# Copies for the query operands of two cross-attentions on ACT instead of DVE, in a four-layer attention and expert stack on eight cores

## The chip, the cores and the metric

The kernel runs on the eight cores of one Trainium2 chip. A core has five engines: PE (matrix multiply, results go to PSUM), DVE (vector), ACT (activation functions and copies), POOL (element-wise work on SBUF) and SP, which only issues transfers here. Each engine works through its own list of instructions in the written order and waits on semaphores for the others. The cores don't talk to each other: cores 2b and 2b + 1 both carry all 256 rows of sequence b through three layers, and each finishes its own 128 rows in the last one. The metric is the device time in microseconds of the slowest core.

## The reference

`x` is 4 sequences of 256 rows by 128; `ctx` is 4 by 512 by 128. Each of four layers adds a cross-attention of 16 heads (head size 8) over `ctx`, then an expert network:

```
x = x + xattn_l(layernorm(x), ctx)
x = x + ffn_l(layernorm(x))

q = split_heads(x @ Wq + bq);  k = split_heads(ctx @ Wk + bk);  v = split_heads(ctx @ Wv + bv)
scores = einsum('bhqd,bhkd->bhqk', q, k) / sqrt(8)      # masked, by layer
out = einsum('bhqk,bhkd->bhqd', softmax(scores), v)
xattn = merge_heads(out) @ Wo + bo
```

Layer 1 swaps the roles in its signature, but queries are again the 256 rows, under the mask `key // 4 <= row`. Layer 2 adds a mask of -inf per row and key. `ffn_0` to `ffn_2` are eight experts weighted by a top-2 gate (all eight are computed); `ffn_3` holds a convolution, a self-attention and eight experts of hidden size 512.

## The kernel before

**Tiles.** A core keeps its 256 rows as two tiles t = 0, 1 of 128 rows (X, XN, XNT). Keys stand in KOPS, head pair by head pair, in a form in which one matmul over 96 rows of bf16 parts gives scores of near fp32 accuracy; QOP is its partner for the queries. Five further rows of QOP hold minus the row maxima.

**The steps of one attention a, tile t**, by the names of the planner; each is a function of the same place in the code:

- query: `turn` (PE, transpose of XN), `kept` (copy PSUM to XNT, 128x128), `project` (PE), `high` (copy PSUM to QPARTS with the bias, to bf16, 128x128), `cut` (DVE: QREST, QPARTS, QPARTS, L765 to L769), and, for g = 0, 1, `place` (PE, 12 matmuls, L564) and `placed` (copy PSUM to QOP, 128x512). `placed` 1 has to be done before any score.
- maxima: for 16 heads `scores` (PE, 128x512, L581, in banks 2 and 3 in turn) and `maxima` (DVE, L783, or L780 with a mask).
- weights: for four groups g of four heads `parts` (POOL), `shift` (PE transpose, L599), `shifted` (ACT, L719); for eight head pairs p `scores_t` (PE, L626, in layer 2 with the mask's L622) and `exps` (ACT, 128x1024, L733). `scores_t` p needs `shifted` p // 2.
- sums: per group `sums` (PE, L649, after both its `exps`), `summed` (ACT copy to OT, L715), `rows` (PE, L665), `divide` (DVE, L789 and L792).
- end: `cols` (PE), `c_kept` (ACT, CT, L738), `out` (PE, L675), `added` (DVE, L800), norm (`out_stats`, `out_root`, `out_scale`), `warm` (PE, matmuls without a reader).

The four copies `kept`, `high`, `placed` 0 and `placed` 1 come out of `attention_copies`, which builds the same functions for either engine; on DVE they show at L813, on ACT at L715. `summed` is always on ACT.

**The blocks.** The program is a chain of blocks with a barrier between. `first_attention` makes attention 0. Then `experts(l)` for l = 0, 1, 2 runs the network of layer l over tile 0 and then tile 1 and mixes in the end of attention l (tile 1) and the start of attention l + 1: its tile 0 lies between the two expert passes and inside the second one, the exponentials of its tile 0 and the query of its tile 1 behind the second pass. So in `experts(1)` the maxima of attention 2, tile 0, stand between the instructions of the second pass. A pass is 8 experts, each of 3 chunks in layer 1 (2 in layer 2): `up` (PE, L1427), `act` (ACT, HG, L1370), `h` (DVE, H, L1328), `down` (PE, L1441), and per expert `weigh` (DVE, L1313). `table` is a load of ACT's function table, since Exp and Gelu or Silu don't share one.

**What sets the order.** `Steps` is a list scheduler that runs when the program is built. It has a cost for each step and engine and a latency, and gives each engine the step that can begin first, ties by the longest way to the end. Costs of the copies are 0.16, 0.25 and 0.57 on ACT and 0.16, 0.20 and 0.60 on DVE. What comes out is a fixed list per engine. The functions below add the steps of the query (`query_steps`, the lines the change touches), of the sums and so on:

Of the kernel before, what the change touches and what calls it, by code (L numbers as in the profile page):

```python
# [117 lines left out]
class Steps:  # L118
# [5 lines left out]
    def add(self, step, *after, us=None, engine=None):  # L124

        engine = engine or next(e for e, names in ENGINES.items() if step[1] in names)
        self.tasks[step] = (engine, ENGINES[engine][step[1]] if us is None else us, [x for x in after if x in self.tasks])
# [62 lines left out]
def build(nc, d, out):  # L190
    ctx = ExitStack()
    with ctx:
# [256 lines left out]
        def query_steps(steps, a, t, before=None):  # L449

            add = steps.add
            first = ("f", "inputs_there")
            if a:
                add((a, "stats", t), ("f", "weigh", NE * (t + 1) - 1))
                add((a, "root", t), (a, "stats", t))
                add((a, "scale", t), (a, "root", t))
                first = (a, "scale", t)


            copies = "dve" if a else "act"  # L460
            add((a, "turn", t), first, *([(*before, HEADS - 1)] if before else []))
            for name, after in (("kept", "turn"), ("project", "kept"), ("high", "project"), ("cut", "high")):
                add((a, name, t), (a, after, t), engine=copies if name in ("kept", "high") else None)
            for g in range(2):
                add((a, "place", t, g), (a, "cut", t), (a, "placed", t, g - 1))
                add((a, "placed", t, g), (a, "place", t, g), engine=copies)
# [382 lines left out]
        def first_attention():  # L849
# [4 lines left out]
            for t in range(NT):  # L854
                query_steps(steps, a, t)
# [156 lines left out]
        def experts(l, before):  # L1012
# [108 lines left out]
            if prep:  # L1121
                score_steps(steps, l, 1, range(LEADS[l], HEADS))
                sum_steps(steps, l, 1, ups, NE, None, [("f", "v_kept"), ("f", "second", 0)])
                query_steps(steps, prep, 0, (l, "maxima", 1))
                score_steps(steps, prep, 0, range(HEADS))
                expert_steps(1)
                if l == 0:
                    steps.add(("f", "unseen"), ("f", "exponentials", 1))
                sum_steps(steps, prep, 0, 2 * ups, 2 * NE, (l, "added", 1), [("f", "second", 1)])
                query_steps(steps, prep, 1, (prep, "maxima", 0))  # L1130
                score_steps(steps, prep, 1, range(HEADS if l == 2 else LEADS[prep]))
                if l == 2:
                    sum_steps(steps, prep, 1)
# [659 lines left out]
```

## Time and profile before

| | us |
|---|---|
| median of 3 runs (lowest, highest) | 372.14 (371.83, 384.49) |
| profiled execution, span of the slowest core (5) | 386.6 |
| the same execution, spans of cores 2 and 3 | 368.4, 368.9 |
| busy on the slowest core: PE, DVE, ACT, POOL | 322.4, 215.7, 189.3, 72.4 |
| L733, 64 exponentials on ACT | 61.6, idle before them 20.8 |
| L783 and L780, maxima on DVE | 51.8 and 21.0 (layer 2's 32) |

The span is from the first to the last instruction of a core; the program's time has about 4 us around it. In this execution most cores show a granted TensorE clock of 0.85 to 0.88 and a span over 383 us, as the slowest of the three runs does (384.49); cores 2 and 3 show a higher clock and a span that fits the median. The rows below are therefore of core 2. Rows of the timeline give start, length, engine, line, operation, written tile, read tiles, and in brackets how long the engine had been idle and what released it.

### The profile page before, as it was taken

Reading aid. Unit: us, or ns where it says so; the run is one execution under the profiler, and the core shown is the slowest. Engines: PE = TensorE matmul, PEld = TensorE weight load, DVE = VectorE, ACT = ScalarE, POOL = GpSimd, SP = SyncE. Lnnn points to the kernel's source line nnn. Section 1 sums busy time; section 2 is a strip of 40 time slices with the busy share of each in tenths; the row PEclk is TensorE's granted clock in tenths of the full one; section 3 lists DMA queues with packets and bytes.
Section 4 is the critical chain, followed back from the end, with each engine's and each line's share of the span. In section 5 each row is a group of like instructions: output and inputs, shape, how many; then the busy total and the mean of one; then the engine's idle time right before and its main releaser. Section 6 shows DMA issues by size and latency. Waiting matters only on the chain. (4 is left out here: it accounts for less than half of the span.)

```text
span 386.6 us, 8778 instructions; the slowest of 8 cores (368.4 to 386.6 us)
## 1 busy us (share of the span) xinstructions
PE 322.4 (83%) x3278; PEld 248.5 (64%) x3278; DVE 215.7 (56%) x677; ACT 189.3 (49%) x400; POOL 72.4 (19%) x160
## 2 busy tenths in 40 slices
PE   3616857999799989999899997999799987598695
PEld 2512536977398847978599663876478745385494
DVE  8605755364963576473876346671599492243322
ACT  2221635788167616368134633447336746167263
POOL 9600006010270105000110101501040010001200
PEclk9999985999878888888888888888899999889999
DMA  3169700110048201100035200120027300000000
GB/s 90 54 162 341 216 13 28 64 35 2 3 108 261 98 2 42 66 18 3 2 104 147 80 2 0 55 68 4 2 78 239 122 2 2 2 0 2 3 0 8
DMA packets 12084, 24.41 MB, mean 63 GB/s; under 512 B 1817, under 2 KB 7434, under 8 KB 11914
## 3 DMA queue, kind: packets, MB, share of 16 engines
q1 hardware_dynamic: 12042, 23.85, 20.2%
q8 instruction: 27, 0.44, 0.5%
q14 instruction: 15, 0.12, 0.1%
HBM read 22.10 MB, written 1.64 MB: 61 GB/s over the span
## 5 line engine op out<-in xcount | busy, mean ns | idle before, releaser
L733 ACT ACTIVATE PT<-PS 128x1024 f32<-128x1024 f32 (+1 forms) x64 | 61.6, 983 | 20.8 <-PE PS L626 17.5
L1441 PE MATMUL PS<-W,H 128*128 128x128 f32 (+1 forms) x352 | 70.4, 301 | 0.1
L581 PE MATMUL PS<-KOPS,QOP 128*128 128x512 bf16 x128 | 51.0, 427 | 19.4 <-issue 9.3
L1427 PE MATMUL PS<-XNT,W 128*128 128x128 f32 (+1 forms) x384 | 64.5, 303 | 1.5 <-DVE H L1328 0.8
L783 DVE TENSOR_REDUCE NM<-PS 128x1 f32<-128x512 f32 x80 | 51.8, 683 | 21.2 <-PE PS L581 20.7
L1441 PEld LDWEIGHTS PS<-W,H 128*128 128x128 f32 (+1 forms) x352 | 58.4, 215 | 1.7 <-DVE X L1313 0.3
L1427 PEld LDWEIGHTS PS<-XNT,W 128*128 128x128 f32 (+1 forms) x384 | 56.4, 210 | 4.1 <-ACT XNT L1355 1.9
L626 PE MATMUL PS<-QOP,KOPS 128*128 128x128 bf16 (+3 forms) x512 | 43.9, 226 | 2.2 <-ACT QOP L719 1.0
L626 PEld LDWEIGHTS PS<-QOP,KOPS 128*128 128x128 bf16 x512 | 36.0, 103 | 14.0 <-issue 8.3
L1364 ACT ACTIVATE H<-PS,C 128x128 f32<-128x128 f32 x96 | 35.1, 367 | 18.0 <-PE PS L1427 10.9
L1370 ACT ACTIVATE HG<-PS 128x128 f32<-128x128 f32 (+1 forms) x80 | 22.0, 277 | 37.6 <-PE PS L1427 33.4
L649 PE MATMUL PS<-PT,V 128*32 128x128 f32 (+1 forms) x1024 | 36.0, 285 | 1.8 <-ACT OT L715 0.9
L293 POOL TENSOR_TENSOR RSTD<-VE,MINUS_HALF 128x1 f32<-128x1 f32 x20 | 10.9, 552 | 140.2 <-DVE VE L288 139.9
L581 PEld LDWEIGHTS PS<-KOPS,QOP 128*128 128x128 bf16 x128 | 12.3, 102 | 37.6 <-DVE NM L783 14.5
L437 POOL CAST HL<-NM 128x4 bf16<-128x4 f32 x36 | 7.1, 197 | 137.7 <-DVE NM L783 90.9
L649 PEld LDWEIGHTS PS<-PT,V 128*32 128x32 f32 x1024 | 27.7, 115 | 6.2 <-ACT PT L733 2.7
L1328 DVE TENSOR_TENSOR H<-PS,HG 128x128 f32<-128x128 f32 (+1 forms) x80 | 22.1, 285 | 12.2 <-ACT HG L1370 11.7
L1427 PE MATMUL PS<-XE,W 128*128 128x128 f32 x128 | 27.9, 316 | 0.3 <-DVE XE L1223 0.3
L1313 DVE SCALAR_TENSOR_TENSOR X<-PS,GA,X 128x128 f32<-128x128 f32 x48 | 16.8, 349 | 20.4 <-PE PS L1441 19.3
L1427 PEld LDWEIGHTS PS<-XE,W 128*128 128x128 f32 x128 | 22.8, 228 | 2.3 <-DVE XE L1223 1.9
L780 DVE CUSTOM_DVE_ANT_0 SEEN<-PS,NEG 128x512 f32<-128x512 f32 x32 | 21.0, 687 | 2.2 <-PE PS L581 2.2
L564 PE MATMUL PS<-QPARTS,PLACE_Q 128*128 128x128 bf16 x192 | 16.6, 251 | 5.6 <-DVE QPARTS L767 3.1
(208 smaller groups left out, 431.8 us busy)
## 6 DMA issues: line engine op xcount, KB each, us to landing
W<-in_we SPq DMA_DIRECT2D x16, 512.0 KB, 7.8
W<-in_we SPq DMA_DIRECT2D x8, 544.0 KB, 5.0
W<-in_we SPq DMA_DIRECT2D x8, 384.0 KB
k_parts<-KPARTS SPq DMA_DIRECT2D x12, 128.0 KB, 1.8
KOPS<-k_parts SPq DMA_DIRECT2D x8, 192.0 KB
KOPS<-k_parts SPq DMA_DIRECT2D x8, 128.0 KB
WA<-in_wattn SPq DMA_DIRECT2D x1, 1024.0 KB
R<-in_rows SPq DMA_DIRECT2D x1, 648.0 KB
```

The costliest lines, as they stand in the source:

```text
L581: pe.matmul(bank(2 + i % 2), QOP[:, i // 2, t * P:(t + 1) * P], KOPS[:, a % 2, i // 2, i % 2, :], start=True, stop=True).then_inc(s["score ...
L626: ins = pe.matmul(o[:, x:x + P - q0], KOPS[:, a % 2, p, m, k * P:(k + 1) * P], QOP[:, p, t * P + q0:(t + 1) * P], start=(a != 2), stop=Tru ...
L649: ins = pe.matmul(bank(6)[32 * j:32 * j + 32, q0:P], V[:, a % 2, k, 9 * h:9 * h + 32], PT[:, (NP * t + h // 2) % 8, y:y + P - q0], start=( ...
L733: act.activation(filled(PT[:, u % 8, :]), filled(PS[u % 2 * 2][:, :]), ACT.Exp, scale=SCALE)\
L780: dve.tensor_tensor_reduce(SEEN[:, c % 2, :], x, NEG2[:, t, :] if a == 2 else NEGC[:, :], 1.0, NEG * 4, ALU.add, ALU.max, m).then_inc(s["m ...
L783: dve.tensor_reduce(m, x, AX.X, ALU.max).then_inc(s["maxed"], 1)
L1313: dve.scalar_tensor_tensor(rows_out[:, t, :], bank(4 + r % 2)[:, 0:P], GA[6][:, t, e:e + 1], rows_out[:, t, :], ALU.mult, ALU.add).then_in ...
L1328: dve.tensor_tensor(H[0:z, n % 4, :], bank(UPS[n % 3])[0:z, P:2 * P], HG[0:z, n % 2, :], ALU.mult).then_inc(f["h_made"], 1)
L1364: act.activation(H[:, n % 4, :], bank(UPS[n % 3])[:, 0:P], ACT.Relu if final else ACT.Gelu, bias=col(f"b1_{l}", nch * rounds[r][1] + c)).t ...
L1370: act.activation(HG[0:z, n % 2, :], bank(UPS[n % 3])[0:z, 0:P], ACT.Gelu if l == 1 else ACT.Silu).then_inc(f["acted"], 1)
L1427: ins = pe.matmul(bank(UPS[u % 3])[0:z, i * P:(i + 1) * P], W[:, e, w:w + z], x, start=True, stop=True)
L1441: pe.matmul(bank(4 + r % 2)[:, 0:P], H[0:z, u % 4, :], W[0:z, e, down0 + c * P:down0 + (c + 1) * P], start=(c == 0), stop=(c == nch - 1)). ...
```

## The change

Which engine makes the four query copies is chosen per attention. Before: ACT in attention 0, DVE in 1, 2 and 3. After: DVE in attention 1 alone.

```diff
--- before.py
+++ after.py
@@ -457,7 +457,7 @@
                 first = (a, "scale", t)
 
 
-            copies = "dve" if a else "act"
+            copies = "dve" if a == 1 else "act"
             add((a, "turn", t), first, *([(*before, HEADS - 1)] if before else []))
             for name, after in (("kept", "turn"), ("project", "kept"), ("high", "project"), ("cut", "high")):
                 add((a, name, t), (a, after, t), engine=copies if name in ("kept", "high") else None)
```

Since the scheduler works with engines and costs, the lists of `experts(1)` and `experts(2)` change beyond the 16 copies. All matmuls stay, as do the transfers and SP's list.

ACT in `experts(1)`, from the end of attention 1's exponentials into the second expert pass; the last L715 rows are `summed` (OT). Before:

```order
L1380 ACT_TABLE_LOAD
L1380 ACTIVATE TABLE<-MINUS_HALF 128x1
L715 ACTIVATE OT<-PS 128x128
L738 ACTIVATE CT<-PS,C 128x128
L1355 ACTIVATE XNT<-PS 128x128
L719 ACTIVATE QOP<-PS 5x2x128
L1370 ACTIVATE HG<-PS 128x128 x2
```

and after:

```order
L1380 ACT_TABLE_LOAD
L1380 ACTIVATE TABLE<-MINUS_HALF 128x1
L715 ACTIVATE XNT<-PS 128x128
L715 ACTIVATE OT<-PS 128x128
L715 ACTIVATE QPARTS<-PS,C 128x128
L738 ACTIVATE CT<-PS,C 128x128
L715 ACTIVATE QOP<-PS,IDF 128x4x128 x2
L1355 ACTIVATE XNT<-PS 128x128
L1370 ACTIVATE HG<-PS 128x128 x2
```

The copies of attention 2's tile 0 stand behind the table load, and the first `shifted` (L719) is no longer ahead of the pass; it comes behind the next table load. On PE only two of the 16 `scores` of that tile stand ahead of the first `up` of the pass, where seven stood.

DVE at the end of the same pass (L1328 is `h`, L1313 `weigh`, L780 with its read-out a `maxima`). Before:

```order
L1328 TENSOR_TENSOR H<-PS,HG 128x128 x2
L1328 TENSOR_TENSOR H<-PS,HG 96x128
L1313 SCALAR_TENSOR_TENSOR X<-PS,GA,X 128x128
L1328 TENSOR_TENSOR H<-PS,HG 128x128 x2
L1313 SCALAR_TENSOR_TENSOR X<-PS,GA,X 128x128
L1328 TENSOR_TENSOR H<-PS,HG 96x128
L780 ISA SEEN,NM<-PS,NEG 128x512
L780 ISA NM 128x1
```

and after:

```order
L1328 TENSOR_TENSOR H<-PS,HG 96x128
L780 ISA SEEN,NM<-PS,NEG 128x512
L780 ISA NM 128x1
L1313 SCALAR_TENSOR_TENSOR X<-PS,GA,X 128x128
L1328 TENSOR_TENSOR H<-PS,HG 128x128
L780 ISA SEEN,NM<-PS,NEG 128x512
L780 ISA NM 128x1
L1328 TENSOR_TENSOR H<-PS,HG 128x128
L1313 SCALAR_TENSOR_TENSOR X<-PS,GA,X 128x128
L780 ISA SEEN,NM<-PS,NEG 128x512
L780 ISA NM 128x1
L1328 TENSOR_TENSOR H<-PS,HG 96x128
```

Three maxima now stand between the last `h` steps of the pass, where none stood.

PE behind that pass, in tile 0 of attention 2 (L622 and L626 with one PS number are one `scores_t`, L649 is `sums`, L545 and L549 are `turn` and `project` of tile 1). Before, where the first `sums` stands:

```order
L599 MATMUL PS3<-IDB,HL 5x128 x2
L545 MATMUL PS1<-IDF,XN 128x128
L622 MATMUL PS2<-NEG2T,IDB 128x512
L626 MATMUL PS2<-QOP,KOPS 128x128 x4
L622 MATMUL PS2<-NEG2T,IDB 128x512
L626 MATMUL PS2<-QOP,KOPS 128x128 x4
L549 MATMUL PS1<-XNT,WA 128x128
L622 MATMUL PS0<-NEG2T,IDB 128x512
L626 MATMUL PS0<-QOP,KOPS 128x128 x4
L622 MATMUL PS0<-NEG2T,IDB 128x512
L626 MATMUL PS0<-QOP,KOPS 128x128 x4
L649 MATMUL PS3<-PT,V 32x128 x16
```

and after:

```order
L649 MATMUL PS3<-PT,V 32x128 x16
L622 MATMUL PS0<-NEG2T,IDB 128x512
L626 MATMUL PS0<-QOP,KOPS 128x128 x4
L622 MATMUL PS0<-NEG2T,IDB 128x512
L626 MATMUL PS0<-QOP,KOPS 128x128 x4
L622 MATMUL PS2<-NEG2T,IDB 128x512
L626 MATMUL PS2<-QOP,KOPS 128x128 x4
L622 MATMUL PS2<-NEG2T,IDB 128x512
L626 MATMUL PS2<-QOP,KOPS 128x128 x4
L545 MATMUL PS1<-IDF,XN 128x128
L599 MATMUL PS3<-IDB,HL 5x128 x2
L649 MATMUL PS3<-PT,V 32x128 x16
```

Before, six `scores_t` are listed ahead of the first `sums`; after, two are, and then each `sums` has two behind it.

## Rows read from the trace of the kernel before

**Rows 1.** Cores: span of core 2 and its mean granted TensorE clock.

```profile
core 2: 368.4 us, clock 0.934
```

**Rows 2.** Stretches, core 2: length; busy us of PE, PEld, DVE, ACT, POOL; clock; DMA.

```profile
181.60:198.80 17.20, 17.09 (x147) 16.85 (x150) 13.88 (x58) 6.85 (x25) 2.50 (x6) 1.00 0.43 120
198.80:213.80 15.00, 14.16 (x217) 10.26 (x215) 6.70 (x20) 11.26 (x15) 1.33 (x4) 1.00 0.25 77
213.80:222.20 8.40, 6.61 (x58) 2.86 (x51) 7.20 (x28) 0.92 (x3) 0.00 (x0) 0.93 0.01 2
222.20:227.80 5.60, 4.72 (x16) 3.23 (x16) 2.16 (x12) 3.18 (x6) 1.97 (x6) 0.50 0.00 0
276.80:290.60 13.80, 12.95 (x238) 10.45 (x238) 8.41 (x24) 11.21 (x17) 1.75 (x6) 1.00 0.54 180
290.60:314.00 23.40, 17.06 (x229) 10.60 (x230) 13.85 (x37) 11.29 (x19) 2.70 (x10) 1.00 0.01 1
```

**Rows 3.** Copies by line, core 2: count, ns min/median/max, first and last start.

```profile
L813 DVE TENSOR_SCALAR QOP<-PS,IDF x12: 749/751/752, 93.2 to 289.3; 128x512 bf16<-128x512 f32 x12
L813 DVE COPY XNT<-PS x6: 290/291/292, 88.1 to 283.3; 128x128 f32<-128x128 f32 x6
L813 DVE TENSOR_SCALAR QPARTS<-PS,C x6: 341/350/352, 90.2 to 284.8; 128x128 bf16<-128x128 f32 x6
...
L715 ACT ACTIVATE QOP<-PS,IDF x4: 681/688/688, 17.4 to 22.1; 128x512 bf16<-128x512 f32 x4
L715 ACT ACTIVATE XNT<-PS x2: 277/277/277, 10.6 to 10.8; 128x128 f32<-128x128 f32 x2
L715 ACT ACTIVATE QPARTS<-PS,C x2: 368/368/368, 11.7 to 12.2; 128x128 bf16<-128x128 f32 x2
```

**Rows 4.** Timeline, core 2, DVE, ACT, PE: start, length, engine, tiles, idle ahead.

```profile
170.63 0.35 DVE L813 TENSOR_SCALAR QPARTS<-PS,C 128x128 bf16<-128x128 f32 x1 [1.99 <-PE PS L549]
...
174.49 0.20 ACT L1380 ACTIVATE TABLE<-MINUS_HALF 128x1 f32<-128x1 f32 x1
...
176.55 0.38 PE L581 MATMUL PS<-KOPS,QOP 128*128 128x512 bf16 x1 [0.85 <-DVE QOP L813]
...
181.14 0.28 ACT L1355 ACTIVATE XNT<-PS 128x128 f32<-128x128 f32 x1 [3.69 <-PE PS L1405]
```

**Rows 5.** Timeline, core 2: two maxima in a row on DVE, two scores on PE.

```profile
214.60 0.69 DVE L780 CUSTOM_DVE_ANT_0 SEEN<-PS,NEG 128x512 f32<-128x512 f32 x1
215.22 0.68 DVE L780 CUSTOM_DVE_ANT_0 SEEN<-PS,NEG 128x512 f32<-128x512 f32 x1
...
215.92 0.59 PE L581 MATMUL PS<-KOPS,QOP 128*128 128x512 bf16 x2
```

**Rows 6.** Timeline, core 2, ACT, from the Exp table load in layer 1.

```profile
198.81 1.28 ACT L1380 ACT_TABLE_LOAD   x1
...
200.32 0.38 ACT L719 ACTIVATE QOP<-PS 5x256 bf16<-5x256 bf16 x1
...
200.81 1.02 ACT L733 ACTIVATE PT<-PS 128x1024 f32<-128x1024 f32 x1
...
202.66 1.94 ACT L733 ACTIVATE PT<-PS 128x1024 f32<-128x1024 f32 x2 [0.42 <-PE PS L626]
```

**Rows 7.** Timeline, core 2, PE: scores_t, sums, scores_t, first score of tile 1.

```profile
199.72 0.39 PE L622 MATMUL PS<-NEG2T,IDB 128*128 128x512 bf16 x1
...
206.67 1.08 PE L649 MATMUL PS<-PT,V 128*32 128x128 f32 x32
...
207.69 0.39 PE L622 MATMUL PS<-NEG2T,IDB 128*128 128x512 bf16 x1
...
214.28 0.38 PE L581 MATMUL PS<-KOPS,QOP 128*128 128x512 bf16 x1
```

**Rows 8.** Timeline, core 2, PE, layer 3: output projection, first score of tile 1.

```profile
260.01 0.46 PE L675 MATMUL PS<-WA,CT 128*128 128x128 f32 x2 [0.55 <-ACT CT L738]
...
290.59 0.38 PE L581 MATMUL PS<-KOPS,QOP 128*128 128x512 bf16 x1 [0.16 <-DVE ON L792]
```

## The prediction

> **What bounds the kernel now.** I read the cores first, then the stretches of one core, then its timeline engine by engine. The profiled execution lies, on the slowest core, at a span of 386.6 us, above the median of the runs (372.14 us). Core 2 spans 368.4 us [rows 1], which leaves 3.7 us around the span if I set it beside the median. All my times are of core 2, and the sum is made as a difference against that 368.4 us; I add the difference to the median unscaled.
>
> No engine bounds the whole of it. The reader should see three kinds of stretch [rows 2]. In the second expert pass of layer 1 (181.6 to 198.8) PE is busy 17.09 of 17.20 us and DVE 13.88: PE is the bound and DVE has 3.3 us to spare. In the first half of layer 2's attention (198.8 to 213.8) PE is busy 14.16 of 15.00 us, ACT 11.26, DVE only 6.70. So DVE, which the change relieves, is the idlest of the three there, and ACT, which it loads, is the one that paces the exponentials. Behind it (213.8 to 222.2) DVE is busy 7.20 of 8.40: eight maxima in a row, which no copy delays. Layer 3 repeats this at 276.8 to 290.6 with ACT at 11.21 of 13.80.
>
> **The copies themselves.** Four query tiles change sides (layers 2 and 3, two tiles each), 16 instructions. On DVE a tile costs 0.291 + 0.350 + 2 x 0.751 = 2.14 us, on ACT, where layer 0 shows the very same forms, 0.277 + 0.368 + 2 x 0.688 = 2.02 us [rows 3]. That is 0.12 us less per tile and 0.5 us in all, if every copy were on the path. I count it inside the chains below. The rows give the QOP copy 63 ns in ACT's favour. The Trainium skill ("VectorE: DVE Perf Modes", section on the TRN2 errata) puts a PSUM-to-SBUF operation at 172 cycles plus the elements on ScalarE and 120 plus the elements on VectorE, at their own clocks; an estimate from that page is 88 ns for this form, and 0.8 us where the rows say 0.5. Either is small beside what the order does.
>
> **What the order does.** Both engines take their work strictly as listed, and the planner lists it anew. Three places count.
>
> *Tile 0 of layer 2, 170 to 181 us.* Before, DVE copied while ACT still made layer 1's exponentials: the QPARTS copy ran at 170.63, the first score at 176.55, 5.9 us behind it [rows 4]. Now "kept" stands behind ACT's table load, which ends at 174.69 [rows 4], so "kept" is done at 175.0 and "high", behind the projection, at about 175.9. Cut, two placings and two placed copies of 0.69 follow, with two warm steps between. Worked out step by step that is some 4.4 us, since layer 1's sums no longer lie between them: first score at about 180.3, 3.7 us later than before. At the old pace of 5.9 us it would be 181.4. That delay alone costs little, as what ends this stretch is layer 1's tail: "summed", divide, CT, projection, residual, norm. Without a placing in front of its last sum on PE and without maxima in front of its norm on DVE that tail is up to 0.8 us sooner; but PE's transpose for the experts stands behind the first score. Its XNT copy starts at about 180.75 against 181.14 [rows 4]. Gain 0.4 (bounds: 0.8 gained, 0.7 lost if the first score came at 181.4).
>
> *The expert pass.* The delay comes back here. Ahead of it stood seven score steps, now two. By the order, DVE has ten maxima between the first and the last H of the pass, where it had six. Four more scores cost PE at least 4 x 0.21 = 0.9 us, since PE has no room there; four maxima cost DVE 4 x 0.62 = 2.5 us [rows 5], against 3.3 us to spare [rows 2]. All four fall among the last seven chunks. PE is the bound and a maximum in front of an H makes it hiccup, so I take 1.1, near the lower end.
>
> *The exponentials of layer 2's tile 0.* This is the main term. Before, the first shift was copied before the pass, and PE could have scores ready when the Exp table was in: table load at 198.81, first exponential 2.00 us later at 200.81 [rows 6]. Now that shift (0.38) is first in line behind the table, and scores_t starts behind it: 1.50 + 0.41 + 0.05, then 1.09 from scores_t to its exponential (199.72 to 200.81) [rows 6, 7]. The first exponential is at +3.05. Further, PE's list had six scores_t steps ahead of the first sum; now each sum over a head group stands in front of the next two scores_t. A sum waits for its own two exponentials, so PE and ACT no longer overlap across head groups. Two exponentials take 1.94; between one two and the next lie 0.05 + 1.02 (sum, 206.67 to 207.69) + 1.09 = 2.15 us [rows 7], and 0.27 more where the projection of tile 1 stands. In that gap lie nearly all of tile 1's copies on ACT (0.28, 0.37, 0.69), hidden; they cost 1.3 us if the gap weren't there. The twos end, from the start of the table load, at 5.2, 9.3, 13.6 and 17.7 us. The last placed copy stands behind all eight (18.4), and the first score of tile 1 follows at 18.5. Before it came at 214.28, 15.5 us after the table load. That is 3.0 us later. In the tail behind it two divides are already done and a copy of sums is a little later; I take 0.15 back. Term: 2.85. Lower bound 1.0 (only the first shift in front, everything else as PE-bound as before), upper bound 2.85 + 1.3 = 4.2 (the copies not hidden after all).
>
> *Layer 3.* Tile 0: the table load again delays "high" (it stands behind it), but the place step waits for PE's sums anyway, and layer 2's tail is rid of a DVE copy in front of its last divide (0.75, of which the divide waited about 0.4). The output projection at 260.01 comes 0.4 to 0.6 sooner, the experts 0.4 [rows 8]. Tile 1: ACT is the bound there, and gets 2.02 us more in 13.8. Five exponentials lie between the first copy and the last; kept, high and the shift between them push the sixth back 0.65, placed the eighth 1.25. The first score comes about 0.7 later than 290.59 [rows 8]; 0.3 of it returns since the divides are no longer between the maxima, 0.2 goes on a later order of exponentials. Together -0.4 + 0.7 - 0.3 + 0.2 = +0.2 (bounds -0.4 and +1.2).
>
> **Sum.** -0.4 + 1.1 + 2.85 + 0.2 = +3.75 us. On 372.14 that is 375.9 us, 1% slower. Bounds together: -0.8 + 0.9 + 1.0 - 0.4 = +0.7, and 0.7 + 2.5 + 4.2 + 1.2 = +8.6.
>
> **The rivals.**
> A, not slower. DVE is what the maxima need, and the change takes 8.6 us of copies from it. If the maxima behind tile 1 really set the end of each half (7.20 of 8.40 us busy [rows 2]), and PE's new list runs as dense as the old one, only the copies' price is left: 372.1 - 0.5 = 371.6. It decides if the gap between head groups on ACT stays well below 1 us, like the 0.42 us ahead of 202.66 [rows 6]. Against it stands that DVE has no copy in that stretch of maxima and is idle ahead of it [rows 2].
> B, slower by more. The four late maxima each stall the H chain for their whole length and the copies on ACT are not hidden: the upper bounds of the second and third term beside the middle of the others, 372.1 - 0.4 + 2.5 + 4.2 + 0.2 = 378.6, or 380.7 with every upper bound. It decides if DVE, not PE, is the engine without idle time in the last third of the pass.
> C, the clock. Granted clock is 1.00 through 198.8 to 213.8, with PE busy 94% of it, and 0.50, that is 1.2 GHz of 2.4, at 222.2 to 227.8, behind a tail in which PE mostly waited [rows 2]. With gaps between head groups PE is busy about 75%. If the clock fell for half of the stretch, some 7 us of PE work would take twice as long: 375.9 + 7 = 383. Against it, 290.6 to 314.0 has PE at 73% and still 1.00 [rows 2]. The Trainium skill ("TensorE: Matmul & The Clock Gate", its table for kernels) ties the half clock to pauses of PE; by that rule the short gaps here leave it at full speed, and the forecast stands. This trace agrees.
> D, the change does nothing: excluded, since the instructions do move to ACT.
>
> **Chances.** The forecast's own case (373.5 to 378.5) 0.72, A 0.13 (a tenth of it faster by over 2%), B 0.11 (half of it over 379.6, where the other bounds join in), C 0.04. The range 372.6 to 379.2 leaves out the outer parts of A, B and C. Within 2%, about what a measurement of this kernel tells from no change, lie 0.90; slower by over 2% 0.09; faster 0.01.
>
> **What would show it.** In the changed profile: ACT's XNT copy at the start of the second pass of layer 1 some 0.4 us sooner; the pass, from it to the table load, 1 us longer; the first exponential 3.0 and not 2.0 us behind the table load; gaps of 2 us on ACT between the exponentials of one head group and the next, each ended by PE L626 and each following a sum L649; the last QOP copy on ACT 18 us behind the table load. In layer 3 the experts 0.4 us sooner relative to their block, and the first score of tile 1 about 0.3 later in the block. I am wrong if the head groups overlap, if the maxima stretch the pass by 2 us or more, or if the granted clock drops between 200 and 220 us.

## The result and the profile after

The changed kernel takes 376.43 us (median of 8 runs, 375.43 to 377.9), the kernel before 372.2 us on the same chip: a ratio of 1.0108, with a 95% interval of 1.0079 to 1.0136. That is 4.2 us or 1.1% slower, well told from nothing, and within the 2% that were set as "the same". The profiled execution took 377.86 us; its slowest core is core 4.

The cores of the changed kernel, span and mean granted clock:

```profile
core 0: 372.2 us, clock 0.945
core 2: 370.6 us, clock 0.921
core 4: 376.1 us, clock 0.927
```

From its page, the groups of the exponentials and of one form of the maxima (busy time, mean ns, idle time ahead):

```profile
L733 ACT ACTIVATE PT<-PS 128x1024 f32<-128x1024 f32 (+1 forms) x64 | 61.0, 985 | 16.5 <-PE PS L626 13.9
L780 DVE CUSTOM_DVE_ANT_0 SEEN<-PS,NEG 128x512 f32<-128x512 f32 x32 | 21.2, 687 | 2.8 <-PE PS L581 2.6
```

The stretches of core 2 that answer to [rows 2]. They are cut at the same work: the second pass of layer 1, layer 2's exponentials, the maxima behind them, the start of the experts, and the maxima of layer 3. The columns are those of [rows 2]: length; busy us of PE, PEld (PE's weight loads), DVE, ACT and POOL, each with the number of instructions; granted clock; DMA:

```profile
179.60:197.40 17.80, 17.80 (x150) 17.08 (x150) 15.38 (x64) 6.61 (x24) 2.45 (x6) 1.00 0.40 123
197.40:216.00 18.60, 16.07 (x225) 11.27 (x224) 6.34 (x24) 13.37 (x22) 1.78 (x6) 1.00 0.17 56
216.00:223.50 7.50, 5.52 (x49) 2.43 (x48) 6.66 (x25) 0.64 (x2) 0.00 (x0) 1.00 0.00 0
223.50:229.00 5.50, 3.63 (x14) 2.84 (x15) 2.15 (x10) 3.13 (x6) 2.48 (x7) 0.76 0.07 23
291.60:316.00 24.40, 18.56 (x231) 10.61 (x229) 13.96 (x37) 11.11 (x18) 2.55 (x10) 0.91 0.01 1
```

The pass is denser (PE 17.80 of 17.80 us, DVE 15.38; between its first and last H it has four maxima more, as its list says), and the exponentials are thinner: 18.6 us where [rows 2] has 15.0, with PE busy 16.07 of them. Where that comes from is in the timeline of ScalarE and TensorE, core 2. [rows 6] and [rows 7] are its counterparts. In this and the later timelines the rows in between are left out:

```profile
197.42 1.28 ACT L1380 ACT_TABLE_LOAD   x1
198.93 0.38 ACT L719 ACTIVATE QOP<-PS 5x256 bf16<-5x256 bf16 x1
200.45 2.12 ACT L733 ACTIVATE PT<-PS 128x1024 f32<-128x1024 f32 x2 [1.14 <-PE PS L626]
202.62 1.08 PE L649 MATMUL PS<-PT,V 128*32 128x128 f32 x32 [0.59 <-ACT PT L733]
203.63 0.39 PE L622 MATMUL PS<-NEG2T,IDB 128*128 128x512 bf16 x1
204.72 1.94 ACT L733 ACTIVATE PT<-PS 128x1024 f32<-128x1024 f32 x2 [0.68 <-PE PS L626]
206.71 1.08 PE L649 MATMUL PS<-PT,V 128*32 128x128 f32 x32 [0.83 <-ACT PT L733]
209.13 1.94 ACT L733 ACTIVATE PT<-PS 128x1024 f32<-128x1024 f32 x2 [0.51 <-PE PS L626]
213.22 1.94 ACT L733 ACTIVATE PT<-PS 128x1024 f32<-128x1024 f32 x2 [1.04 <-PE PS L626]
215.04 0.69 ACT L715 ACTIVATE QOP<-PS,IDF 128x512 bf16<-128x512 f32 x1
215.79 0.39 PE L581 MATMUL PS<-KOPS,QOP 128*128 128x512 bf16 x1
```

The two engines take turns. PE's sum (L649) waits for the pair of exponentials of its own head group, the next score steps (L622) stand behind the sum, and the next pair on ACT waits for them (L626). From the end of one pair (202.57) to the next (204.72) lie 2.15 us, then 2.47, then 2.15. The first exponential is 3.03 us behind the table load, the first score of tile 1 18.37 us.

**A ruler.** On all eight cores of the changed kernel the same stretch has the same length within 0.02 us in the first four columns below, while the time ahead of them differs by 3.9 us from core to core. So single stretches tell more than whole times do. The kernels of the rows below are those of the experiments. In the tables they run between starts of ScalarE rows: A, from the Exp table load of layer 1's tile 1 to the next table load. B, to the CT copy of that tile (L738). C, over the second expert pass to the next Exp table load. D, to the CT copy of layer 2's tile 0. E, from the table load behind the exponentials of layer 2's tile 1 to that tile's CT copy. F, from there over layer 2's second expert pass to layer 3's Exp table load. G, from that load to the CT copy of layer 3's tile 1. Cores at full granted clock:

| us | core | A | B | C | D | E | F | G |
|---|---|---|---|---|---|---|---|---|
| before | 2 | 12.25 | 3.88 | 21.73 | 21.26 | 5.66 | 17.56 | 34.20 |
| after | 2 | 12.02 | 3.23 | 22.32 | 23.74 | 4.91 | 17.64 | 35.33 |
| layer 2 only | 2 | 12.02 | 3.24 | 22.32 | 23.74 | 5.67 | 17.56 | 34.21 |
| layer 3 only | 2 | 12.26 | 3.88 | 21.73 | 21.26 | 4.90 | 17.65 | 35.06 |
| old lists, copies on ACT | 3 | 12.45 | 4.51 | 21.74 | 21.26 | 6.42 | 17.56 | 34.32 |
| new lists, copies on DVE | 2 | 12.02 | 3.23 | 22.47 | 23.97 | 5.34 | 17.82 | 35.12 |
| shift first, sums later | 2 | 12.02 | 3.23 | 23.07 | 23.48 | 4.90 | 17.65 | 35.22 |
| layer 3's tile 0 only | 2 | 12.25 | 3.88 | 21.74 | 21.25 | 4.91 | 17.64 | 34.20 |

In most executions of the later kernels, the one before included, most cores were held at a granted clock of about 0.81 in A to D, so these kernels are read on such cores ("held" below), and only against others like them:

| us, clock held | core | A | B | C | D |
|---|---|---|---|---|---|
| before | 0 | 13.23 | 4.69 | 24.99 | 23.74 |
| after, run again | 0 | 12.85 | 3.49 | 26.08 | 25.97 |
| shift first | 0 | 12.85 | 3.48 | 26.93 | 24.96 |
| sums later | 0 | 12.85 | 3.49 | 26.08 | 28.21 |
| both | 0 | 12.86 | 3.49 | 26.93 | 27.20 |
| new front, old tail | 2 | 12.85 | 3.48 | 26.07 | 24.36 |

### The profile page after: what moved, and what is told of

It reads as the page before. It is cut to its first block and busy times, and to the rows that moved or that the text cites. A ratio compares the mean times of both kernels' runs of the same rounds, so it can differ in the third digit from the quotient of the medians.

```text
span 376.1 us, 8778 instructions; the slowest of 8 cores (370.1 to 376.1 us)
## 1 busy us (share of the span) xinstructions
PE 305.6 (81%) x3278; PEld 234.8 (62%) x3278; DVE 206.2 (55%) x661; ACT 194.8 (52%) x416; POOL 72.6 (19%) x160
## 5 line engine op out<-in xcount | busy, mean ns | idle before, releaser
L1441 PE MATMUL PS<-W,H 128*128 128x128 f32 (+1 forms) x352 | 65.9, 283 | 0.8 <-DVE X L1313 0.6
L581 PE MATMUL PS<-KOPS,QOP 128*128 128x512 bf16 x128 | 48.4, 402 | 21.6 <-issue 10.4
L1427 PE MATMUL PS<-XNT,W 128*128 128x128 f32 (+1 forms) x384 | 61.7, 292 | 1.4 <-ACT XNT L1355 1.1
L1427 PEld LDWEIGHTS PS<-XNT,W 128*128 128x128 f32 (+1 forms) x384 | 53.5, 201 | 3.7 <-ACT XNT L1355 1.9
L1441 PEld LDWEIGHTS PS<-W,H 128*128 128x128 f32 (+1 forms) x352 | 53.7, 196 | 3.0 <-DVE X L1313 1.4
L626 PE MATMUL PS<-QOP,KOPS 128*128 128x128 bf16 (+3 forms) x512 | 41.5, 219 | 2.3 <-ACT QOP L719 1.4
L626 PEld LDWEIGHTS PS<-QOP,KOPS 128*128 128x128 bf16 x512 | 33.9, 99 | 13.3 <-ACT QOP L719 4.6
L649 PE MATMUL PS<-PT,V 128*32 128x128 f32 (+1 forms) x1024 | 33.5, 271 | 4.0 <-ACT PT L733 2.9
L649 PEld LDWEIGHTS PS<-PT,V 128*32 128x32 f32 x1024 | 25.7, 109 | 8.5 <-ACT PT L733 5.2
L1328 DVE TENSOR_TENSOR H<-PS,HG 128x128 f32<-128x128 f32 (+1 forms) x80 | 21.8, 284 | 10.5 <-ACT HG L1370 8.6
L1427 PE MATMUL PS<-XE,W 128*128 128x128 f32 x128 | 25.3, 291 | 0.3 <-DVE XE L1223 0.3
L1313 DVE SCALAR_TENSOR_TENSOR X<-PS,GA,X 128x128 f32<-128x128 f32 x48 | 16.9, 351 | 13.9 <-PE PS L1441 12.7
L789 DVE RECIPROCAL RC<-PS 128x4 f32<-128x4 f32 x32 | 5.8, 180 | 33.2 <-PE PS L665 33.2
L780 DVE CUSTOM_DVE_ANT_0 SEEN<-PS,NEG 128x512 f32<-128x512 f32 x32 | 21.2, 687 | 2.8 <-PE PS L581 2.6
L719 ACT ACTIVATE QOP<-PS 5x256 bf16<-5x256 bf16 x32 | 12.1, 377 | 19.4 <-PE PS L599 18.7
```

Of the source, the lines that this page charges most:

```text
L581: pe.matmul(bank(2 + i % 2), QOP[:, i // 2, t * P:(t + 1) * P], KOPS[:, a % 2, i // 2, i % 2, :], start=True, stop=True).then_inc(s["score ...
L626: ins = pe.matmul(o[:, x:x + P - q0], KOPS[:, a % 2, p, m, k * P:(k + 1) * P], QOP[:, p, t * P + q0:(t + 1) * P], start=(a != 2), stop=Tru ...
L649: ins = pe.matmul(bank(6)[32 * j:32 * j + 32, q0:P], V[:, a % 2, k, 9 * h:9 * h + 32], PT[:, (NP * t + h // 2) % 8, y:y + P - q0], start=( ...
L780: dve.tensor_tensor_reduce(SEEN[:, c % 2, :], x, NEG2[:, t, :] if a == 2 else NEGC[:, :], 1.0, NEG * 4, ALU.add, ALU.max, m).then_inc(s["m ...
L1313: dve.scalar_tensor_tensor(rows_out[:, t, :], bank(4 + r % 2)[:, 0:P], GA[6][:, t, e:e + 1], rows_out[:, t, :], ALU.mult, ALU.add).then_in ...
L1328: dve.tensor_tensor(H[0:z, n % 4, :], bank(UPS[n % 3])[0:z, P:2 * P], HG[0:z, n % 2, :], ALU.mult).then_inc(f["h_made"], 1)
```

## The experiments

**1. One layer alone.** Theory: nearly all of the loss is layer 2's. Rival: it comes copy by copy, half in each layer.

```diff
-            copies = "dve" if a == 1 else "act"
+            copies = "dve" if a in (1, 3) else "act"    # layer 2 only
+            copies = "dve" if a in (1, 2) else "act"    # layer 3 only
```

> Only the eight copies of layer 2 run on ScalarE; those of layer 3 stay on VectorE. Theory (nearly the whole loss lies in layer 2, by the lists that the planner writes for it): 3.1 to 3.5 us over the kernel before, so 375.3 to 375.7 us, with the stretch from the Exp table load to the last exponential pair of layer 2's tile 0 and its division about 2.5 to 2.7 us longer than before. Rival (the loss comes by and by, as much in layer 3 as in layer 2, eight copies each): about half of 4.2 us, 374.3 us.

> Only the eight copies of layer 3 run on ScalarE; those of layer 2 stay on VectorE. Theory: 0.2 to 1.2 us over the kernel before, 372.4 to 373.4 us: tile 0 gains 0.4 to 0.7 us ahead of the experts and tile 1 loses 0.6 to 1.6 us. The expert pass of layer 1 and the exponentials of layer 2 take as long as before. Rival (as much in each layer): 374.3 us.

With layer 2 alone the one run with no core held took 375.46 us, and A to D are those of the changed kernel (together +2.20 us over before), E to G those of before. With layer 3 alone it is the other way round: A to D as before, E -0.76, F +0.09, G +0.86, together +0.2 us. By the stretches the two parts add up, and the rival's even halves fall. The whole time of layer 3 alone does not say so: the one run with no core held took 374.86 us, above the 372.4 to 373.4 expected and nearer to the rival's 374.3. In it one core spanned 373.1 us and the other seven 366.9 to 368.7; no trace shows what held up that core, so it stays open.

**2. Order against engine.** The planner decides both: which engine copies, and by that how all other work is listed. These two kernels part them. The copies are planned on one engine, and then moved in the finished list to the other, each at its planned start.

```diff
+        for step in sorted(self.moved, key=begins.get):
+            order[self.tasks[step][0]].remove(step)
+            to = order[self.moved[step]]
+            to.insert(sum(begins[x] <= begins[step] for x in to), step)
...
+            if a >= 2:
+                for step in ((a, "kept", t), (a, "high", t), (a, "placed", t, 0), (a, "placed", t, 1)):
+                    steps.moved[step] = "act"    # on the lists of before; "dve" on the new ones
```

> The planner plans with the copies on VectorE, as before, and writes the same lists for all other work; only then are the sixteen copies put into ScalarE's list, each at the time that was planned for it. Theory (the loss is the other order of scores, maxima, shifts and sums, not the engine on which the copies run): 371.4 to 372.7 us, no slower than the kernel before; the exponentials of layer 2's tile 0 have their gaps of before (first exponential 2.0 us behind the Exp table load, last step of them 15 to 16 us behind it). Rival (the copies themselves get in the way of ScalarE's exponentials): 375 to 376.5 us, as the changed kernel.

> The other way round: the lists of the changed kernel for all work, and then the sixteen copies moved back to VectorE, each at the time that was planned for it. Theory (the order is the loss): 375.8 to 377.3 us, about as the changed kernel, with its late first exponential (3.0 us behind the table load) and its gaps of about 2 us at the sums. Rival (the copies on ScalarE are the loss): 372 to 373 us.

In stretch D the answer is plain. With the old lists all four copies of tile 1 (XNT, QPARTS and two of QOP) sit among ACT's exponentials and D is 21.26 us, that of before to 0.01. With the new lists and the copies on DVE it is 23.97. This is ACT on core 3 with the old lists (line numbers are 10 higher, so L743 is the exponential, L725 the copy, L729 the shift):

```profile
197.86 1.28 ACT L1390 ACT_TABLE_LOAD   x1
199.85 1.03 ACT L743 ACTIVATE PT<-PS 128x1024 f32<-128x1024 f32 x1
203.80 0.28 ACT L725 ACTIVATE XNT<-PS 128x128 f32<-128x128 f32 x1 [0.15 <-PE PS L555]
205.59 0.36 ACT L725 ACTIVATE QPARTS<-PS,C 128x128 bf16<-128x128 f32 x1
205.85 1.03 ACT L743 ACTIVATE PT<-PS 128x1024 f32<-128x1024 f32 x1
208.75 0.68 ACT L725 ACTIVATE QOP<-PS,IDF 128x512 bf16<-128x512 f32 x1
209.37 1.02 ACT L743 ACTIVATE PT<-PS 128x1024 f32<-128x1024 f32 x1
212.29 0.68 ACT L725 ACTIVATE QOP<-PS,IDF 128x512 bf16<-128x512 f32 x1
219.12 0.37 ACT L748 ACTIVATE CT<-PS,C 128x128 f32<-128x128 f32 x1 [3.61 <-PE PS L680]
```

and this with the new lists and the copies on DVE, core 2. The same four pairs stand there with nothing between them but the copies of sums and shifts, and still wait for PE:

```profile
199.13 2.12 ACT L743 ACTIVATE PT<-PS 128x1024 f32<-128x1024 f32 x2 [1.14 <-PE PS L636]
203.40 1.94 ACT L743 ACTIVATE PT<-PS 128x1024 f32<-128x1024 f32 x2 [0.68 <-PE PS L636]
207.81 1.94 ACT L743 ACTIVATE PT<-PS 128x1024 f32<-128x1024 f32 x2 [0.99 <-PE PS L636]
211.91 1.94 ACT L743 ACTIVATE PT<-PS 128x1024 f32<-128x1024 f32 x2 [1.75 <-PE PS L636]
```

The whole time of the first kernel was expected to be that of before. It was not: its median was 390.59 us beside 388.23 for the kernel before, nearly all with cores held. A + B is 16.96 us against 16.13, and E 6.42 against 5.66, 1.6 us more in all. The copies of the tile 0's were free on DVE there and are not on ACT, core 3:

```profile
171.61 1.28 ACT L1390 ACT_TABLE_LOAD   x1
173.01 0.67 ACT L725 ACTIVATE QOP<-PS,IDF 128x512 bf16<-128x512 f32 x1
173.59 0.27 ACT L725 ACTIVATE OT<-PS 128x128 f32<-128x128 f32 x1
174.62 0.69 ACT L725 ACTIVATE QOP<-PS,IDF 128x512 bf16<-128x512 f32 x1 [0.77 <-PE PS L574]
176.12 0.37 ACT L748 ACTIVATE CT<-PS,C 128x128 f32<-128x128 f32 x1 [0.81 <-PE PS L680]
```

A placed copy that DVE made at once waits here behind the table load, and the first scores stand behind it on PE, ahead of the tail of layer 1. The new lists put PE's placings behind the last transpose of that tail (L670), and B drops to 3.23, whoever copies. So "order" explains D, and "order and engine must fit" explains A, B and E. The second kernel took 374.48, 374.49 and 377.24 us in its runs with no core held; two of the three are under the 375.8 to 377.3 expected. Its A to G sum to 119.97 us, 0.8 over the changed kernel's 119.19, so the whole times don't follow the stretches here.

**3. Which part of the order.** Two moves on the changed kernel's lists, each alone and both together.

```diff
+                put("act", (2, "shifted", 0, 0), ("f", "act", ups * 2 - 1))      # shift first
+                for g in range(3):                                               # sums later
+                    put("pe", (2, "sums", 0, g), (2, "scores_t", 0, 2 * g + 3))
+                    put("act", (2, "summed", 0, g), (2, "exps", 0, 2 * g + 3))
+                    put("act", (2, "shifted", 0, g + 1), (2, "exps", 0, 2 * g))
```

> The changed kernel, with one copy on ScalarE moved: the copy of the first shifts of layer 2's tile 0 stands ahead of the Exp table load again, as in the kernel before, and not behind it. Theory (the late first exponential is this copy): the table load is put off by at most 0.4 us, the first exponential comes 2.0 to 2.4 us behind the load where the changed kernel has 3.03, and the stretch from the Exp table load to tile 0's last copy is 0.6 to 1.0 us shorter than 23.75 us. Rival (the first scores behind the expert pass are late for another reason, the two maxima that stand there): the stretch stays within 0.2 us of 23.75.

> The changed kernel, with the group sums of layer 2's tile 0 moved back: TensorE does the sums of group g only after the scores of step 2g+3, ScalarE copies them behind the exponential 2g+3, and copies the shifts of the next group one exponential earlier. Theory (each sum that TensorE does ahead of the next two score steps starves the exponentials by about a microsecond and a half per group, where the kernel before has a gap once): the stretch from the Exp table load to tile 0's last copy is 1.3 to 2.2 us shorter than 23.75 us. Rival (the copies of tile 1 between the exponentials are what opens the gaps): 23.4 to 23.8 us.

> Both moves at once (first shifts ahead of the table load, sums later); all sixteen copies stay on ScalarE. Theory: the stretch from the Exp table load to tile 0's last copy comes back to 21.2 to 21.8 us (21.26 in the kernel before, 23.75 in the changed one), and the kernel takes 373.7 to 374.6 us. Rival (ScalarE is simply full with eight more copies): no shorter than 22.9 us, and the kernel 375.5 us or more.

> The changed kernel once more, as the yardstick of this chip for the two below: 12.02, 3.23, 22.32 and 23.75 us for the four stretches from the Exp table load of layer 1's tile 1 over the next table load, the last attention copy and the next Exp table load to the last copy of layer 2's tile 0, on cores whose clock is not held down.

> The same kernel as in the run of the first shifts' copy ahead of the table load, whose cores were all held at a lower clock. There the stretch from the Exp table load to tile 0's last copy was 24.96 us, and 27.20 us with the sums moved later as well. Theory: beside the changed kernel of this call it is 0.6 to 1.0 us shorter, and the expert pass ahead of it 0.4 to 0.8 us longer, so that next to nothing is left of it. Rival (the first shifts' copy sets the whole row of exponentials): shorter by 2 us or more.

The shift copy ahead of the table load shortens D by 1.01 us (25.97 to 24.96), as expected, and lengthens C by 0.85, so 0.16 is left; its two profiles gave the same four lengths. The changed kernel, run again, had two cores at full clock too, with the lengths expected of it (12.02, 3.23, 22.32 and 23.75 on core 4). With the sums later D grew, by 2.24 us with the clock held (28.21), where a gain of 1.3 to 2.2 was expected. With both moves it is 27.20 on a held core and 23.48 on core 2 at full clock, where 21.2 to 21.8 were expected: missed. No whole time gained either, all with cores held: 391.94 us (one run) with the shift first, 394.92 (one run) with the sums later, 392.89 with both, beside 389.85 for the kernel before. The rows of core 2 show why both moves bring so little:

```profile
202.50 0.38 PE L622 MATMUL PS<-NEG2T,IDB 128*128 128x512 bf16 x1
203.03 1.08 PE L649 MATMUL PS<-PT,V 128*32 128x128 f32 x32
204.30 0.28 PE L599 MATMUL PS<-IDB,HL 128*5 128x128 bf16 x2
204.62 0.38 ACT L719 ACTIVATE QOP<-PS 5x256 bf16<-5x256 bf16 x1 [1.58 <-PE PS L599]
205.02 1.02 ACT L733 ACTIVATE PT<-PS 128x1024 f32<-128x1024 f32 x1
206.75 0.38 PE L622 MATMUL PS<-NEG2T,IDB 128*128 128x512 bf16 x1
```

I had moved the sum (L649) and ACT's shift copy (L719), but not the shift on PE (L599). It stood behind the sum, ACT's shift copy waited 1.58 us for it with an exponential queued behind, and nothing overlapped. The edit was wrong, not yet the theory.

The 28.21 and 27.20 hold something else as well. In both kernels PE stands still for 1.85 us behind that shift. On four of the six held cores with both moves, and on seven of the eight with the sums later, the granted clock then fell from 0.81 to 0.50 for 3 us or more; on the others it did not. Both moves, core 0 and core 4, the row that ends the pause and the 4.35 us from there:

```profile
221.09 0.55 PE L549 MATMUL PS<-XNT,WA 128*128 128x128 f32 x2 [1.85 <-ACT XNT L715]
221.15:225.50 4.35, 4.35 (x41) 3.12 (x45) 0.87 (x3) 1.39 (x2) 0.00 (x0) 0.57 0.01 4
226.62 0.55 PE L549 MATMUL PS<-XNT,WA 128*128 128x128 f32 x2 [1.85 <-ACT XNT L715]
226.70:231.05 4.35, 4.35 (x64) 3.41 (x65) 0.87 (x3) 1.78 (x4) 0.00 (x0) 0.81 0.01 4
```

D is 27.20 on core 0 and 25.20 on core 4, whose clock also rose to 1.00 for the last 9 us. With the sums later, two cores were both back at 1.00 for the last 8.5 us: the one with the fall has 27.62, the one without 26.33. By that pair some 1.3 us of the 2.24 is the half clock, an estimate, and the rest the order.

The next kernel takes the whole sequence of before from there on.

```diff
+                tails = {"pe": "scores_t00 scores014 scores_t01 scores015 shift02 scores_t02 shift03 turn1 scores_t03 "
+                               "project1 scores_t04 sums00 scores_t05 place10 scores_t06 sums01 scores_t07 place11 sums02 "
...
+                         "act": "shifted01 exps00 shifted02 exps01 exps02 kept1 shifted03 exps03 high1 exps04 summed00 "
+                                "exps05 placed10 exps06 summed01 exps07 placed11 summed02 summed03 c_kept0",
...
+                    order[engine][start:] = tail
```

> The changed kernel up to the end of layer 1's second expert pass (all copies on ScalarE, scores and maxima spread as it has them), and from the first exponential of layer 2's tile 0 on the order of the kernel before on TensorE, VectorE and ScalarE; only the copy of the first shifts still stands behind the table load. Theory (the order of shifts, steps and sums in this stretch is the loss; moving the sums alone failed because the next group's shifts stood behind them on TensorE): from the Exp table load to the last copy of tile 0 21.9 to 22.6 us, where the changed kernel has 23.75 and the one before 21.26. Rival (the two maxima and scores more that the expert pass takes, or the copies between exponentials, drag this stretch whatever its order): 23.2 us or more.

The numbers expected were for a full clock, and all cores were held in this run, so it reads against the second table: D is 24.36 us, 1.61 under the changed kernel's 25.97 and 0.62 over before's 23.74. The theory's 21.9 to 22.6 beside 23.75 was a gain of 1.15 to 1.85, the rival's at most 0.55. A to C are the changed kernel's. Of the 2.23 us that D lost, then, the interleaving of shifts, steps and sums is 1.61, and 0.62 is left with the first shift copy behind the table load; whether that copy makes all of the 0.62 was not tested. The whole time fell less than the stretch did: two runs of 390.9 us, beside 392.19 for the changed kernel run again and 390.18 for the one before, all with cores held. ACT on core 2:

```profile
208.72 1.28 ACT L1400 ACT_TABLE_LOAD   x1
210.23 0.38 ACT L719 ACTIVATE QOP<-PS 5x256 bf16<-5x256 bf16 x1
212.24 1.02 ACT L733 ACTIVATE PT<-PS 128x1024 f32<-128x1024 f32 x1 [0.78 <-PE PS L626]
233.08 0.37 ACT L738 ACTIVATE CT<-PS,C 128x128 f32<-128x128 f32 x1 [3.64 <-PE PS L670]
```

**4. The part that gains.** Only layer 3's tile 0 keeps its copies on ACT.

```diff
-            copies = "dve" if a else "act"
+            copies = "act" if a == 0 or (a == 3 and t == 0) else "dve"
```

> The kernel before, with only the four copies of layer 3's tile 0 on ScalarE. Theory: the passage from layer 2's second expert pass to layer 3 is 0.7 us shorter as in the changed kernel (from the table load to the last attention copy 4.91 us, was 5.66), the rest as before: 371.2 to 371.9 us, a little faster than before. Rival (the loss of the changed kernel in layer 3's own exponentials comes from tile 0's copies too): those take 35.1 to 35.3 us from their table load to the last copy of tile 0, was 34.2, and the kernel 372.2 to 372.6 us.

> The kernel before with only the four copies of layer 3's tile 0 on ScalarE, timed once more against it, since the first timing left an interval of 0.985 to 1.0036. Theory: 0.67 us less than before, all of it between the last Gelu table of layer 2 and layer 3's first scores, and 34.2 us for layer 3's exponentials as before: a ratio of 0.998, which the interval may or may not tell from 1. Rival (the whole gain is given back behind it): ratio 1.000 and the expert pass of layer 2 or tile 0's exponentials longer by 0.7 us.

E is 4.91 us (5.66 before), F 17.64 (17.56), G 34.20 as before: 0.67 us kept, none given back at full clock. On held cores E is 5.0 to 5.2 where the kernel before has 5.7 to 6.0. The first timing gave a ratio of 0.9943 (0.985 to 1.0036), the second 0.9971 (0.9947 to 0.9995). That is faster than the kernel before by about 1 us, measured with most cores held, and just told from nothing. G also shows that layer 3's loss in the changed kernel is tile 1's: it is 35.06 with all eight copies planned on ACT, and 34.20 here.

## Why the prediction held in sum, and where its terms did not

The forecast was 375.9 us and 3.75 us more; measured were 376.43 and 4.2. By stretches of core 2, from starts of ACT's rows, the first two terms below were each too high by about half a microsecond:

- *Start of layer 1's second pass, forecast -0.4.* From the Exp table load to the XNT copy of the experts: 20.19 us before, 19.25 after, so -0.94: -0.23 in A, ahead of the stretch that I had looked at, and -0.71 behind it. The forecast was that the tail would gain 0.8 and give half of it back, as "PE's transpose for the experts stands behind the first score"; that half was mis-sized, hardly any was given back. The tail of layer 1 runs undisturbed once the placings stand behind its last transpose (3.88 to 3.23 in B), and this gain is the order's: it is the same with the copies on DVE.
- *Expert pass, forecast +1.1.* From that XNT copy to the Exp table load: 17.67 to 18.32, +0.65, under the lower bound of 0.9. PE has no idle time in it (17.80 of 17.80), where before it had 0.11 us in the pass [rows 2]. The forecast counted four more scores from the pass's first `up` on; from the XNT copy on they are three, ten where seven stood, as one of the old seven (at 181.38) lies between that copy and the `up`. Three at the forecast's 0.21 are 0.63, which is the term; the hiccups behind the maxima, for which it had added 0.2, are not seen. DVE took its four more maxima in what it had to spare.
- *Exponentials of layer 2's tile 0, forecast +2.85.* To the next block's table load: 24.65 to 27.39, +2.74. The first exponential at +3.03 (forecast 3.05), gaps of 2.15, 2.47 and 2.15 (2.15, 2.42, 2.15), the first score of tile 1 at +18.37 (18.5). The copies on ACT are hidden, as counted; the old lists show that they would be even without the gaps, so the upper bound of 4.2 and rival B had a cost in them that does not exist here. With the new lists the ACT copies are even 0.2 us better than the DVE copies (23.74 against 23.97).
- *Layer 3, forecast +0.2.* E and F -0.67 (forecast -0.4 for tile 0), G +1.13 on core 2 and +0.86 on cores 0 and 4 (forecast +0.6). Cores 0 and 4 keep a granted clock of 1.00 through G; on core 2 it falls to 0.50 some 1.4 us before G ends. Together +0.2 to +0.5. The sum came near, its parts did not. The forecast had 0.7 for copies that push the exponentials and so the first score of tile 1; from the Exp table load to that score are 13.59 us on core 2, where 13.53 were. With the old lists and the copies on ACT, G is 34.32, 0.1 over before; with the new lists and the copies on DVE it is 35.12. So the copies cost about 0.1 and the "later order of exponentials", taken at 0.2, is the price.
- *Left out.* These terms sum to +2.9 us, and 1.3 us of the 4.2 are in none. The forecast let core 2 stand for the kernel, with 3.7 us around its span. But in the runs that list their cores the time is 1.8 us over the span of the slowest core, seldom more (377.86 against 376.1 here), and the slowest is not core 2, whose own span grew by 2.2 us only. Part of the 1.3 is rival C in small. At the start of layer 2's experts two cores stay longer at half clock. The stretches, core 0:

```profile
224.20:228.00 3.80, 3.28 (x13) 2.45 (x13) 1.57 (x7) 2.95 (x6) 1.74 (x5) 0.65 0.06 20
228.00:232.00 4.00, 4.00 (x21) 4.00 (x20) 2.00 (x14) 1.95 (x5) 4.00 (x4) 0.50 0.14 47
```

and the same work on core 2:

```profile
225.00:229.00 4.00, 3.48 (x14) 2.66 (x14) 1.77 (x8) 2.95 (x6) 1.93 (x6) 0.67 0.09 32
229.00:233.00 4.00, 4.00 (x34) 3.76 (x32) 2.26 (x14) 2.20 (x7) 4.00 (x3) 0.90 0.10 34
```

Core 0 does 21 matmuls in the four microseconds in which core 2 does 34. From this pass's table load to the next one it needs 17.47 us, core 2 15.97. Core 4, the slowest and so the one that sets the time, needs 17.42. On these two the half clock lasts about 7 us, on the other six about 3.5. Over all profiles, on cores not held, the pass takes more than 17 us on six of the 18 with the changed kernel's lists for layer 2 (this kernel in two profiles, and layer 2 only), and at most 16.05 on the eight with the new lists and the copies on DVE and on the 14 with the old lists. On those 14 the clock mostly fell about 3 us ahead of this table load, where PE has less to do. Core 4 also starts A 1.67 us or more after every other core, and needs 58.7 us behind G, where all but core 0 need 57.5 to 58.1. How the missing 1.3 us divides between these is argued from the rows and not tested; it stays open.

For the stretch that rival C named, 197.4 to 216.0, the clock stayed at 1.00 with PE busy 86%. Behind it, in the changed kernel, PE stands still for 1.85 us just ahead of the table load, and on all eight cores the clock falls behind that pause; with both moves of the third experiment a pause of 1.85 us was followed by a fall on four cores and by none on the other four. In the kernel before, the clock fell at 221 us on core 2, behind a stretch in which PE was busy 2.54 of 4.00 us and no single wait was over 0.6 us:

```profile
217.00:221.00 4.00, 2.54 (x9) 1.07 (x10) 3.82 (x16) 0.37 (x1) 0.00 (x0) 1.00 0.00 0
221.00:223.40 2.40, 1.62 (x5) 0.30 (x2) 1.27 (x5) 0.00 (x0) 0.55 (x1) 0.51 0.00 0
```

The Trainium skill ("TensorE: Matmul & The Clock Gate", its table for kernels) ties the half clock to pauses of PE. The traces agree in part: the fall comes behind a pause in the changed kernel, but behind short waits alone in the kernel before. The forecast's words for that tail, that PE "mostly waited" there, overstate it.

Rival A fell by its own condition: the gap between head groups is 2.15 us and not below 1. From the first score of tile 1 to the next table load the changed kernel needs 9.02 us (215.79 to 224.81), the one before 9.18 (214.28 to 223.46): a relief of 0.16, as taken back in the forecast (0.15), and no more. The total came out near the forecast by luck in part: two terms were too high by 1.0 us together, and 1.3 us, the clock among them, was left out.

## What to carry over

Where a planner writes the lists, a change of one step's engine is first a change of everybody's order. Hold the lists fixed and move only the step, then hold the step and move the lists; these two kernels part the causes. Here moving the copies changed the main stretch by 0.0 us on the old lists and by -0.2 on the new ones, and the order by 2.5 to 2.7. Elsewhere the two had to fit: on the old lists the same copies cost 1.6 us in A, B and E. When engines feed each other pairwise, each sum that waits for its own group's exponentials is better listed behind the next group's steps, and the shift that these need ahead of it on every engine; one of them left behind undid the rest.

## What the chip showed that I had not expected

In stretches A to D equal lists repeat to 0.02 us over eight cores at an equal clock (C is 22.32 or 22.33 on all), while the start of the program differs by 3.9 us between cores. So 0.1 us in a stretch is readable where 1 us in a whole time is not. And a lower granted clock does not scale a kernel evenly: on cores held at 0.81, C of the changed kernel grows from 22.32 to 26.08 us (17%) and D from 23.74 to 25.97 (9%). PE is busy 24.8 us of C's 26.08 and 22.8 of D's 25.97 on a held core, so D has more in it that doesn't wait for PE.

The clock can also make a comparison of two orders misleading. Both moves of the third experiment make D 0.26 us shorter than the changed kernel's at full clock (23.48) and 1.23 longer on core 0 with the clock held (27.20). That is not the held clock as such but a fall to 0.50 behind PE's pause of 1.85 us. The two held cores without that fall, whose clock rose to 1.00 late in D, have 25.20 and 25.42 us, and the changed kernel's two held cores with the same rise have 25.66 and 25.59: there the order with both moves is again the shorter one.
